# Adapter projections of two samples per product, partition copies by DMA, and x on ScalarE's queue

### Which function is being tuned?

```python
def lora_add(base, inp, A, B):
    Ab = A[layer_idx][lora_indices]
    Bb = B[layer_idx][lora_indices]
    t = jnp.einsum('bri,bni->bnr', Ab, inp)
    return base + jnp.einsum('bor,bnr->bno', Bb, t) * SCALE
gate = lora_add(jnp.einsum('bnh,fh->bnf', x, W_gate), x, A_gate, B_gate)
up = lora_add(jnp.einsum('bnh,fh->bnf', x, W_up), x, A_up, B_up)
act = jax.nn.silu(gate) * up
down = lora_add(jnp.einsum('bnf,hf->bnh', act, W_down), act, A_down, B_down)
```

### What was edited?

- `t_gu` treats pairs of samples: for each pair and each 128 features one matmul whose 128 weight columns are the high parts and the rests of the pair's A rows, against the high part of the pair's 256 tokens, and one with the 64 high columns against the rest of x. 32 matmuls of 256 columns stand in place of 24 of 512. The rows that came from A's rest are copied out of PSUM by ScalarE and added by VectorE (`low_t`, `mask_t`).
- Of each stacked operand ScalarE writes the high part once, in one group of 32 partitions; the second copy is made by GpSimd's DMA queue from one group of 32 partitions to another (`copy_b`, `copy_r`), and TensorE waits for it.
- The order of the first chunks' work changes on ScalarE, VectorE and TensorE.
- The four loads of the first half of x are issued by ScalarE's queue, and SyncE's queue begins with the two chunks of the first weights, the indices and the second weights.

```diff
--- before.py
+++ after.py
@@ -109,7 +109,7 @@
         w_sum = at("w_sum", 90.5, [P, 4, QT])
         WSH = ring("WSH", 94.5, 2, [P, SLOTS, QT], F32R, 7)
         WSL = ring("WSL", 108.5, 2, [P, SLOTS, QT], F32R, 7)
-        b_raw = at("b_raw", 122.5, [2 * PAIR, PAIRS, QT])
+        b_raw = at("b_raw", 122.5, [3 * PAIR, PAIRS, QT])
         BGU = ring("BGU", 126.5, 2, [3 * PAIR, PAIRS, QT], F32R, 4)
         RGU = at("RGU", 134.5, [3 * PAIR, HALVES, 4, QT], F32R)
         act1 = at("act1", 142.5, [P, FC, TOK])
@@ -123,7 +123,8 @@
         wd_raw = ring("wd_raw", 186.5, 2, [P, D], F32, 2)
         ad_raw = at("ad_raw", 198.5, [P, B, FC, RANK])
         ADN = ring("ADN", 204, 4, [P, 2, HS * RANK], F32R, 0.5)
-        TM = ring("TM", 206, HALVES, [PAIR, 4, QT], F32, 8)
+        TM = ring("TM", 206, HALVES, [2 * PAIR, TOK], F32, 2)
+        TB = ring("TB", 210, HALVES, [2 * PAIR, TOK], F32, 4)
         TDM = at("TDM", 206, [P, TOK])
         bd_raw = at("bd_raw", 208, [HS * RANK, HALVES, D])
         TD1 = at("TD1", 208, [P, TOK], F32R)
@@ -134,8 +135,7 @@
         RT = at("RT", 220, [P, 2 * KD * P - P + RC], F32R)
 
         a_raw = at("a_raw", 70.5, [P, B, 2 * KD, RANK])
-        AH = at("AH", 74.5, [P, HALVES, 2 * KD, HS, RANK], F32R)
-        AL = at("AL", 78.5, [P, HALVES, 2 * KD, HS, RANK], F32R)
+        AX = at("AX", 74.5, [P, KD, PAIRS, 2, 2, 2, RANK], F32R)
 
         WDH = ring("WDH", 190.5, 2, [P, D], F32R, 2) + ring("WDHb", 86.5, 2, [P, D], F32R, 2)
         WDL = ring("WDL", 194.5, 2, [P, D], F32R, 2) + ring("WDLb", 90.5, 2, [P, D], F32R, 2)
@@ -180,7 +180,8 @@
         warm_zero, rt_zero, idle_zero = sems("warm_zero", "rt_zero", "idle_zero")
         x_hi, x_lo, a_hi, a_lo, b_hi, b_lo = sems("x_hi", "x_lo", "a_hi", "a_lo", "b_hi", "b_lo")
         w0_hi, w0_lo, w_hi, w_lo, s_part, s_sum, s_hi, s_lo = sems("w0_hi", "w0_lo", "w_hi", "w_lo", "s_part", "s_sum", "s_hi", "s_lo")
-        t_done, t_masked, r_hi, r_copy, r_lo = sems("t_done", "t_masked", "r_hi", "r_copy", "r_lo")
+        t_done, t_low, t_sum, t_masked, r_hi, r_lo = sems("t_done", "t_low", "t_sum", "t_masked", "r_hi", "r_lo")
+        b_copy, r_copy = [sem("b_copy0"), sem("b_copy1")], [sem("r_copy0"), sem("r_copy1")]
         tx_sum, tx_hi, tx_lo = sems("tx_sum", "tx_hi", "tx_lo")
         gate_done, sil_done, act_done = ([sem(f"{n}{h}") for h in range(HALVES)] for n in ("gate_done", "sil_done", "act_done"))
         p1_done, seeded, u2_done, s2_done, u3_done, s3_done, u4_done, up0_done, z_done, u1_done = sems(
@@ -207,6 +208,15 @@
         def rt(i, k, n=RC, first=0):
             return RT[:, (i * KD + k) * P + first:(i * KD + k) * P + first + n]
 
+        def b_first(c):
+            return 2 * PAIR * (c % 2)
+
+        def a_tile(b, which):
+            return AX[:, :, b // 2, which, :, b % 2, :]
+
+        def a_of(b):
+            return a_raw[:, b].rearrange("p (k g) r -> p k g r", g=2)
+
         def wd_slot(n):
             return n % 2 if n < FC else (n - FC + 2) % 4
 
@@ -221,16 +231,9 @@
             def load_w0(j):
                 sp.dma_start(w_raw[:, 2 * j:2 * j + 2, :], w_gu[0, :, 2 * j * QT:2 * j * QT + 2 * QT]).then_inc(w0_in[j], 16)
 
-            def load_x(k):
-                sp.dma_start(XF[:, k, half(0)], x[0, :, k, :]).then_inc(x_in[k], 16)
-
             load_w0(0)
-            load_x(0)
+            load_w0(1)
             sp.dma_start(ids_sb[:, :], ids[0:1, :]).then_inc(ids_in, 16)
-            load_x(1)
-            load_w0(1)
-            load_x(2)
-            load_x(3)
             sp.dma_start(w_sum[:, :, :], w_gu[1]).then_inc(w1_in, 16)
             sp.wait_ge(ids_in, 16)
             who = {}
@@ -244,7 +247,7 @@
                 if c >= 2:
                     sp.wait_ge(b_lo, c - 1)
                 for b in range(B):
-                    row = PAIR * (c % 2) + RANK * (b % 2)
+                    row = b_first(c) + RANK * (b % 2)
                     sp.dma_start(b_raw[row:row + RANK, b // 2, :], b_gu[bass.DynSlice(who[b], 1), c].rearrange("a r n -> r (a n)")).then_inc(b_in[c % 2], 16)
 
             def load_w(c):
@@ -275,8 +278,7 @@
             load_wd(2)
             load_b(4)
             load_w(4)
-            sp.wait_ge(r_copy, 2)
-            sp.wait_ge(r_lo, 2)
+            sp.wait_ge(r_lo, 4)
             for b in range(B):
                 sp.dma_start(bd_raw[RANK * (b % HS):RANK * (b % HS) + RANK, b // HS, :],
                              b_dn[bass.DynSlice(who[b], 1)].rearrange("a r n -> r (a n)")).then_inc(bd_in, 16)
@@ -315,12 +317,32 @@
                 pool.dma_start(XF[:, k, half(1)], x[1, :, k, :]).then_inc(x_in[KD + k], 16)
             pool.dma_start(lang_i[:, :], ids[1:2, :].partition_broadcast(P)).then_inc(lang_in, 16)
 
+            def copy_b(c):
+                pool.wait_ge(b_hi, c + 1)
+                r, other = b_first(c), 2 * PAIR - b_first(c)
+                pool.dma_start(BGU[c % 2][other:other + PAIR], BGU[c % 2][r:r + PAIR]).then_inc(b_copy[c % 2], 16)
+
+            def copy_r(h):
+                for g in range(2):
+                    pool.wait_ge(r_hi, 2 * h + g + 1)
+                    r, other = g * PAIR, PAIR - g * PAIR
+                    pool.dma_start(RGU[other:other + PAIR, h, 2 * g:2 * g + 2], RGU[r:r + PAIR, h, 2 * g:2 * g + 2]).then_inc(r_copy[h], 16)
+
+            copy_b(0)
+            copy_r(0)
+            copy_b(1)
+            copy_r(1)
+            for c in range(2, FC):
+                copy_b(c)
+
 
         @block.scalar
         def _(act):
             def high(dst, src):
                 return nc.scalar.activation(dst, src, ACT.Copy)
 
+            for k in range(KD):
+                act.dma_start(XF[:, k, half(0)], x[0, :, k, :]).then_inc(x_in[k], 16)
             act.wait_ge(warm_zero, 1)
             nc.scalar.activation(warm[:, :], warm[:, :], ACT.Silu)
 
@@ -331,7 +353,8 @@
 
             def split_a(h):
                 act.wait_ge(a_in[h], 16 * HS)
-                high(AH[:, h].rearrange("p k b r -> p b k r"), a_raw[:, h * HS:(h + 1) * HS]).then_inc(a_hi, 1)
+                for b in range(h * HS, h * HS + HS):
+                    high(a_tile(b, 0), a_of(b)).then_inc(a_hi, 1)
 
             def split_w(c):
                 act.wait_ge(w1_in if c == 1 else w_in, 16 if c == 1 else 16 * (c - 1))
@@ -350,14 +373,18 @@
                 act.wait_ge(b_in[c % 2], 16 * B * (c // 2 + 1))
                 if c >= 2:
                     act.wait_ge(gate_done[1], c - 1)
-                rows = b_raw[PAIR * (c % 2):PAIR * (c % 2) + PAIR]
-                high(BGU[c % 2][PAIR:2 * PAIR], rows)
-                high(BGU[c % 2][0:PAIR], rows).then_inc(b_hi, 1)
+                r = b_first(c)
+                high(BGU[c % 2][r:r + PAIR], b_raw[r:r + PAIR]).then_inc(b_hi, 1)
+
+            def low_t(h):
+                act.wait_ge(t_done, h + 1)
+                high(TB[h][:, :], TGU[h][2 * PAIR:4 * PAIR, :]).then_inc(t_low, 1)
 
             def rhs_gu(h):
-                act.wait_ge(t_masked, 4 * h + 4)
-                high(RGU[0:PAIR, h], TM[h][:, :, :]).then_inc(r_hi, 1)
-                high(RGU[2 * PAIR:3 * PAIR, h], TM[h][:, :, :]).then_inc(r_copy, 1)
+                act.wait_ge(t_masked, h + 1)
+                for g in range(2):
+                    r = slice(g * PAIR, g * PAIR + PAIR)
+                    high(RGU[r, h, 2 * g:2 * g + 2], TM[h][r, :]).then_inc(r_hi, 1)
 
             def split_t(t):
                 act.wait_ge(tx_sum, t + 1)
@@ -418,8 +445,7 @@
                 high(WDH[wd_slot(n)][:, :], wd_raw[n % 2][:, :]).then_inc(wd_hi, 1)
 
             def split_bd(j):
-                act.wait_ge(r_copy, 2)
-                act.wait_ge(r_lo, 2)
+                act.wait_ge(r_lo, 4)
                 act.wait_ge(bd_in, 16 * B)
                 high((BD1[0:64], BD1[64:128], BD2[0:64])[j], bd_raw[:, :, :]).then_inc(bd_hi, 1)
 
@@ -447,28 +473,30 @@
             split_x(6)
             split_x(7)
             split_a(1)
+            split_t(T1)
+            low_t(0)
             split_b(0)
             rhs_gu(0)
+            low_t(1)
             split_b(1)
             rhs_gu(1)
             silu(0, 0)
             silu(1, 0)
-            split_t(T1)
+            split_t(T2)
             silu(0, 1)
             split_w(2)
-            split_t(T2)
+            split_b(2)
             split_t(T3)
-            split_t(T4)
-            split_b(2)
-            split_act0(0)
-            split_wd(0)
             silu(1, 1)
             split_w(3)
-            split_act0(1)
-            split_wd(1)
             silu(2, 0)
             split_s(3)
             split_b(3)
+            split_act0(0)
+            split_wd(0)
+            split_t(T4)
+            split_act0(1)
+            split_wd(1)
 
             for c in range(PLAIN, FC):
                 more = c + 1 < FC
@@ -595,9 +623,9 @@
                 rest(PL[:, k, half(h)], XF[:, k, half(h)], PH[:, k, half(h)]).then_inc(x_lo, 1)
 
             def split_a(h):
```

(72 more changed lines are left out.)

### What did one profiled run look like?

One profiled execution on the slowest core, in us unless ns is written; L12 is line 12 of the kernel. 1 busy time (PEld: TensorE's weight loads), 2 busy tenths in 40 slices (PEclk: granted clock), 3 DMA queues, 4 the chain that ended last, 5 costly groups with the idle time before them and its releaser, 6 DMA issues.

```text
span 310.3 us, 4084 instructions
## 1 busy us (share of the span) xinstructions
PE 304.4 (98%) x1370; PEld 246.9 (80%) x1370; DVE 191.3 (62%) x379; ACT 147.8 (48%) x245; POOL 4.9 (2%) x13
## 2 busy tenths in 40 slices
PE   8999989999999999999999999999999999999995
PEld 6888868888888888888888878888877868778784
DVE  1588998646658575865656667935546464453444
ACT  4568696716476756666554545722234330400100
POOL 2400000000000000000000000000000000000000
PEclk9999999999999999999999999999999999999999
DMA  6825413422120303121024623114000000000303
GB/s 190 277 55 174 139 42 121 112 75 76 44 101 18 104 16 110 27 86 35 0 80 172 241 117 91 48 25 180 0 0 3 0 0 0 2 0 0 135 2 135
DMA packets 13142, 23.54 MB, mean 76 GB/s; under 512 B 2850, under 2 KB 6306, under 8 KB 12738
## 3 DMA queue, kind: packets, MB, share of 16 engines
q1 hardware_dynamic: 12722, 22.13, 21.6%
q0 software_dynamic: 400, 1.16, 1.3%
HBM read 21.18 MB, written 2.10 MB: 75 GB/s over the span
## 4 chain that ended last, share of the span: by engine, by line
PE 91%; DVE 5%; ACT 2%; issue 1%; POOL 0%; DVEq 0%; ACTq 0%; POOLq 0%
PE bank L920 26%; PE bank L921 25%; PE bank L922 25%; PE bank L937 3%; PE bank L1017 2%; PE bank L984 2%; PE bank L983 2%; DVE TXL L590 1%; ACT RGU L322 1%; PE bank L1150 1%; PE bank L1151 1%; DVE XF L913 1%; DVE TF L653 1%; ACT BGU L322 1%; PE bank L1029 1%
## 5 line engine op out<-in xcount | busy, mean ns | idle before, releaser
L920 PE MATMUL bank<-PH,WSH 128*128 128x512 f32 x88 | 34.6, 393 | 0.0
L921 PE MATMUL bank<-PL,WSH 128*128 128x512 f32 x88 | 34.5, 392 | 0.0
L922 PE MATMUL bank<-PH,WSL 128*128 128x512 f32 x88 | 34.3, 389 | 0.0
L920 PE MATMUL bank<-PH,LH 128*128 128x512 f32 x80 | 31.6, 395 | 0.0
L922 PE MATMUL bank<-PH,LL 128*128 128x512 f32 x80 | 31.2, 389 | 0.0
L921 PE MATMUL bank<-PL,LH 128*128 128x512 f32 x80 | 31.1, 389 | 0.0
L920 PE MATMUL bank<-TXH,WSH 128*128 128x512 f32 x64 | 25.0, 391 | 0.0
L921 PE MATMUL bank<-TXL,WSH 128*128 128x512 f32 x64 | 25.0, 391 | 0.0
L922 PE MATMUL bank<-TXH,WSL 128*128 128x512 f32 x64 | 24.9, 389 | 0.0
L322 ACT ACTIVATE BGU<-b_raw 32x1024 fp32r<-32x1024 f32 x22 | 23.4, 1062 | 1.6 <-DMA b_raw<-in_b_gu 1.2
L590 DVE TENSOR_TENSOR BGU<-b_raw,BGU 32x1024 fp32r<-32x1024 f32 x11 | 13.4, 1217 | 10.4 <-ACT BGU L322 10.2
(11 more groups left out here) (172 smaller groups left out, 652.3 us busy)
## 6 DMA issues: line engine op xcount, KB each, us to landing
wd_raw<-in_w_dn SPq DMA_DIRECT2D x22, 256.0 KB, 2.7
w_raw<-in_w_gu SPq DMA_DIRECT2D x9, 512.0 KB, 3.4
l_raw<-in_l_w SPq DMA_DIRECT2D x2, 1536.0 KB, 6.3
out_t<-XF SPq DMA_DIRECT2D x8, 256.0 KB, 2.1
b_raw<-in_b_gu SPq DMA_DIRECT2D x88, 16.0 KB, 1.6
XF<-in_x SPq DMA_DIRECT2D x4, 256.0 KB, 5.2
XF<-in_x POOLq DMA_DIRECT2D x4, 256.0 KB, 4.8
q_sc<-in_q_scale SPq DMA_DIRECT2D x1, 1024.0 KB, 4.8
```

Of the source, the lines that this page charges most:

```text
L920: nc.tensor.matmul(bank, wh, mh, start=start, stop=False, skip_group_check=True)
L921: nc.tensor.matmul(bank, wh, ml, start=False, stop=False, skip_group_check=True)
L922: return nc.tensor.matmul(bank, wl, mh, start=False, stop=stop, skip_group_check=True)
```

### How long did it take before?

| | before |
|---|---|
| median of three runs | 312.0 us (311.75 to 312.12) |
| the profiled execution, its time | 312.08 us |
| its span in the trace | 310.3 us |
| TensorE matmuls busy | 304.4 us, 98% of the span |
| VectorE busy | 191.3 us, 62% |
| ScalarE busy | 147.8 us, 48% |
| GpSimd busy | 4.9 us, 2% |
| DMA | 23.54 MB, mean 76 GB/s |
| granted TensorE clock | full in all 40 slices |

### What was predicted before the run?

TensorE, busy for 98% of the span, was taken to bound the kernel. Shorter projection (1.6 us) and the vanished wait (1.28 us) save 2.9 us, copies cost 1.0: 312.0 - 2.9 + 1.0 = 310.1 us, range 308.8 to 311.9.

### What happened to the run time?

New time over old: 1.019, so slower.

The changed kernel takes 318.24 us (median of six runs, 317.0 to 318.99) against 312.14 us for the kernel before (six runs, 311.75 to 312.37): a ratio of 1.019, interval 1.0169 to 1.0212. The profiled execution took 318.99 us, with a span of 317.2 us. So the change costs 6.1 us in the median, where 2 us less than before was forecast.

What follows compares the result with a forecast made beforehand.

Steps and rivals of the forecast that it cites:

- The projection gets shorter: Adapter projection on TensorE, 18.08 to 23.52 us: 32 matmuls of 256 columns take 3.84 us instead of 5.44, so 1.6 us go.
- The old wait ahead of the third B chunk's product goes: TensorE's 1.28 us wait before the adapter product at 43.28 us goes, by one ScalarE pass instead of two and earlier order.
- The copies cost 1.0 us: New partition copies through GpSimd's queue: first half's at about 28 us, wanted at 27.4, second B copy slightly late; 1.0 us lost.
- A wait costs its own length: Waits on TensorE entered the sum by their lengths alone: 1.28 us going, 1.0 us added for the copies.
- The rest of the kernel stays bound by TensorE: Beyond the projection, the third B chunk's wait and the copies, TensorE still sets the time; no further term was added.
- The queue that issues x gives nothing by itself: Start of the kernel: moving x to ScalarE's queue can't by itself pull TensorE's start forward, only keep operands on time.
- The strongest way to the other side: Copies take 5.0 us, three holding TensorE 1.2 us more each; last x chunk 0.5 us late: near 313.2 us; slower given 0.10.

### Why was the prediction wrong?

The forecast was 310.1 us, 2.0 us less than before; the change took 318.24 us, 6.1 us more. The main cause of the 6.1 us is that operands come too late for TensorE at two places. The first adapter products waited 3.44 us for theirs, and the lower clock behind that cost 3.1 us more in the profiled execution. Some 25 us on, put-off splits cost 2.76 us. In one run three of the four parts of a main product were moved ahead of adapter products, so that TensorE had useful work while their operands were made, and the first down-projection splits were put back in front. With everything else of the change left in, that kernel took 312.80 us (ratio 1.0013 to before). Alone, the shifted main product gave 315.52 us, and the early splits gave 315.99 us. The whole change took 318.24 us.

- **The projection gets shorter: right.** The forecast said 3.84 us for 32 matmuls of 256 columns; it takes 4.0 us instead of 5.44, a gain of 1.44 us where 1.6 was said.
- **The old wait ahead of the third B chunk's product goes: right.** The forecast gave two reasons, one ScalarE pass instead of two and an earlier place in the order of both engines. The runs show the second at work, and not the first. Before, ScalarE's second pass over the chunk ended at 41.84 us and VectorE's run of three token-sum rests at 41.98 us, so a second pass less would have moved nothing by itself. In the changed kernel the time doesn't show this yet: the rest was ready at 43.74 us, later than before (43.23 us), and no wait was left only because TensorE itself came to that product at 47.22 us. With the main product shifted and the splits back in front, it was ready at 40.09 us, ahead of the product at 43.33 us. There ScalarE's one pass ended at 37.65 us and VectorE took the rest up at 38.87 us, so a second pass of 1.04 us would still have been in time. From start to start, 1.44 us went.
- **The copies cost 1.0 us: this term failed, and its path most.** The forecast put the copy for the first adapter product at 28 us, with a transfer of 2.6 us, the shorter of the two small ones that GpSimd's queue had made. TensorE went on at 30.59 us. The last ScalarE cast of the first half's masked projection ended at 25.98 us, and its copy, issued at 26.26 us, took 4.2 us to land. So of the 2.5 us by which it missed 28 us, 1.6 were the transfer and the rest a later issue. ScalarE had started on the projection 2 us after it was done, since a token sum of x and its cast stood ahead in its order. The copy of the second B chunk, issued at 27.96 us, took 4.2 us too and ended the second idle time at 32.2 us. The four copies of 64 KB took 3.3 to 4.2 us while SyncE's loads kept the DMA engines busy. TensorE was idle for 3.44 us. Nor is it shown that copies off the path would be enough: with the copied rows filled early from zeros, the kernel still took 317.51 us. The second B chunk's rest came almost as late, and the A rows landed later in that run.
- **A wait costs its own length: this was taken for granted and is false here.** The forecast added the waits alone. The granted clock from 33.2 to 37.5 us was 0.50 in the changed kernel, that is the lower of the two levels, 1.2 in place of 2.4 GHz, right behind the idle time; from 28.0 to 30.6 us, while TensorE still waited, it was 1.00. Matmuls of 512 columns started 0.43 us apart instead of 0.23; in the profiled execution this cost 3.1 us. With matmuls on zeros in the idle time and nothing else changed, the clock stayed at 1.00 and the kernel took 317.01 us, 1.3 us less by the ratios. The page on TensorE in the Trainium skill ("TensorE: Matmul & The Clock Gate", the part on the clock gate) says that the array runs throttled unless activity releases it. That agrees with these rows: the operands came no sooner with the fillers, and only the clock was different.
- **"The rest of the kernel stays bound by TensorE": failed.** The reordering put the first down-projection splits behind others. On VectorE they now stood ahead of the last token sum. ScalarE waited 2.73 us for that sum, in front of the seed (a bank that it fills before TensorE adds to it), and TensorE waited 1.42 us for the seed. They also release a load in SyncE's in-order queue, so the fifth weight chunk was issued at 58.26 us instead of 50.33. ScalarE waited for it in front of the snapshot (a bank that it copies out), and TensorE waited 1.01 us for that. With these splits alone put back, the kernel took 315.99 us, and of the two waits 0.45 us was left.
- **The queue that issues x gives nothing by itself: right.** With x put back on SyncE's queue, the kernel took 318.17 us.
- **The strongest way to the other side had the right place and a fraction of the size.** It named copies that hold TensorE longer, with 313.2 us at the end, about 1 us above the kernel before where 6.1 came. The transfer times it used, 2.6 to 5.0 us, enclose those of the copies that TensorE waited for (4.2 us). Its sum is also off: three times 1.2 us more and 0.5 us, added to 310.1, make 314.2; 313.2 comes out only if the 1.0 us for the waits is dropped. It counted neither the clock, nor the late start of the chain, nor the order's cost.

For the copy, the Trainium skill ("DMA: Bandwidth & Descriptors", the anatomy of a transfer on the gpsimd path) has a fit, about 2.0 us and 436 KB per us. As an estimate, that is 2.15 us for 64 KB. The median here was 3.6 us with other queues busy. For 128 KB the estimate is 2.3 us. The eleven such copies of the whole kernel had a median of 2.2 us, which agrees, and the two of this stretch took 2.3 and 4.2 us. For a chain of this kind the measured time under load decides.

What remains open: what faster copies or an earlier start of their chain would each give in time. In the run meant to take the copies out the A rows landed later too, no run started the chain earlier, and ScalarE making the copies itself wasn't tried. Why the copies took up to 4.2 us is argued from the busy DMA engines beside them, not shown by a run without the loads.

### What carries over to other kernels?

Before work is taken from the engine that sets the time, write down for each operand that it will wait for when that operand is ready, along the whole chain of the other engines in their program order, a transfer included at what transfers take under the load of that moment. A gap on TensorE may cost nearly as much again behind it, as here 3.44 us idle and then 3.1 us of slow matmuls in the profiled execution, so fill it with work that is ready rather than leave it. And when a split or cast is put off because nobody wants its result yet, look at what it now stands ahead of on its own engine, and at what its semaphore releases: a load in an in-order queue may stand behind it, with others behind that load. When a wait is gone, check whether its operand came sooner or the engine came later.

### What did the runs show of the hardware?

- The half clock came right behind idle times of 2.6 and 0.7 us with four matmuls between them (changed kernel), of 1.8 us (copies from zeros) and of 1.7 us (main products moved, in the profiled execution alone; the other three kept a mean clock of 0.999 or more). It didn't come after 1.28 us in the kernel before, nor after 1.51 us near 21 us (copies from zeros), nor after 1.42 and 1.01 us near 58 and 63 us in the changed kernel, nor after the four waits of 0.25 to 0.93 us. It lasted some 3 to 7 us.
- A copy of 64 KB between partitions through GpSimd's queue took 3.3 to 4.2 us, at a time when the DMA engines were busy for 0.93 of 26 to 28 us. The eleven copies of 128 KB took 2.1 to 4.7 us, 2.2 in the median over the whole kernel. Each issue occupied GpSimd 0.5 us.
- A matmul of 256 columns starts 0.12 us after the one before, with weights of 64 and of 128 columns alike, and one of 512 columns 0.23 us after. So splitting one of 512 in two costs nearly nothing (16 matmuls of 256 columns took 2.0 us, the first of them 0.23).
